# Plain fp32 products for queries, keys and values, five score banks in the last half of attention, and the second layer's choice of experts in three groups

## The chip, the core and the metric

The kernel runs on one core of a Trainium2 chip. A core has a matrix engine (TensorE, PE in the views, with its weight loads as PEld), VectorE (DVE), ScalarE (ACT), GpSimd (POOL) and a queue engine that starts transfers (SP); they run their own instruction streams and meet through semaphores. The metric is the time of one execution on the device in microseconds (us), the median of several.

## What is computed

Four layers, each added to its input x of 4 sequences x 512 tokens x 256 channels: a gated recurrent layer, a mixture of experts, attention with 16 heads of 16 channels, and the same mixture of experts again.

```python
x = x + recurrent(layernorm(x))
x = x + moe(layernorm(x))
# attention:
q, k, v = (x @ wq.T), (x @ wk.T), (x @ wv.T)          # (B, 16 heads, T, 16)
q, k, v = _l2norm(q), _l2norm(k), _l2norm(v)
scores = jnp.einsum('bhqd,bhkd->bhqk', q, k) * tau[0]
scores = jnp.where(causal, scores, -jnp.inf)
out = softmax(scores) @ v * nu[0]
# moe: 16 experts in 4 groups of 4; a group's score is the sum of its two best
scores = jax.nn.sigmoid(xf @ gate_w.T)
# two best groups, in them the two best experts, weights tw normalised to 1
out = shared + sum over e of combine[:, e] * (silu(xf @ w1[e]) @ w2[e])
```

## The kernel before

A tile is 128 tokens, 4 tiles a sequence (TT), 16 tiles in all. The kernel has four stages in a row: the recurrent layer, `moe("m1", 0)`, `attention()` and `moe("m2", 1)`. Each engine's stream is written out by hand.

**Experts (moe).** A token's row is sent to a region of DRAM for each of its two experts (`send_pool`, line 329, one indirect DMA on POOL for each tile and choice), and then pairs of tiles are read back, multiplied by their expert's weights (lines 1004 and 1036), and stored by indirect DMA. Which region a token goes to comes from the choice: `route_groups` and `route_experts` pick, `route_ranks` counts on DVE, `rank_pe` (line 303) makes ranks with three small matmuls, `slots_dve` turns them into addresses. A choice is made for a group of sequences, by `GROUPS`: in the first layer (0, 1) and (2, 3), in the second (0, 1, 2) and (3). The choice of the second layer's first group is made inside attention, that of the last group after it; SENT = 8 tiles are sent inside attention, the other 8 after it, by `late`.

**Attention** works on eight halves u (a sequence, and 8 of its 16 heads), each spread over slots: half u begins at slot g = 14 u, and the loop over g on every engine does whatever the lists G_... put at g - 14 u. In one half: products for queries, keys and values (G_QKV, slots 0 to 3, one 128-token tile each, line 1171 `split_product`), norms (DVE, POOL), transposes to qT and kT, scores of the queries to find row maxima (G_X, slots 14 to 24, two banks XB, maxima on DVE at line 1543), the maxima turned (G_NM, slot 26, line 1285) and sent by a DMA of SP into a row of qT (line 1157), scores again transposed (G_S, slots 29 to 40, a pair of heads' steps each, line 1236) into three banks SB, exponentials on ACT (line 1345), weighted sums (G_PV, slots 32 to 42, line 1317), turned back and divided (G_OUT). So three halves overlap. A pair of scores waits until the exponentials up to two before it have freed their bank (`c_p`).

The products are exact to about fp32 by splitting: ACT rounds x (turned by PE) to the format fp32r as `xTh` (line 1327), DVE subtracts to get the rest `xTl` (`low_x`, line 1508), the weights are split likewise during the first expert layer (ACT line 829, POOL line 808, from `stage_q`), and a product is three matmuls: high x high, low x high, high x low.

The second layer's work inside attention sits at slots named F_...: moments F_LN, transposes F_X, gate F_GATE (line 207, 16 columns each), then for the group of three sequences the choice at 124, 125, 126, ranks and slots at 130, scatters at 131 to 138. The loop ends at slot 142; the last half's maxima are slots 112 to 122, its transposed scores slots 127 to 138.

## Time and profile before

| | us |
|---|---|
| median of 3 runs | 821.62 |
| lowest, highest | 821.0, 822.93 |
| profiled execution, whole | 827.41 |
| its span, first to last instruction | 825.4 |
| recurrent layer, about | 0 to 115 |
| first expert layer, about | 115 to 270 |
| attention | 270 to 658.5 |
| second expert layer | 658.5 to 825 |
| busy: PE, DVE, ACT, POOL | 654.5, 495.0, 343.2, 309.5 |
| granted clock of PE, mean | 0.854 |

The rows below come from one profiled execution. Each instruction has a start and a duration; matmuls overlap in the records, so the distance of starts tells what one costs. A plain fp32 matmul shows as two records, an fp32r one or a transpose as one. The granted clock is 1.0 at 2.4 GHz and 0.5 at 1.2 GHz. A wait in brackets behind a row is the idle time of the engine ahead of it and what ended it.

### The profile page before, as it was taken

How to read it: one execution, taken by the hardware profiler on the slowest of the kernel's cores; microseconds unless marked ns; L12 is line 12 of the kernel's file. 1: busy time of each engine (PE TensorE's matmuls, PEld its weight loads, DVE VectorE, ACT ScalarE, POOL GpSimd, SP SyncE). 2: the span in 40 equal slices, each digit the busy share in tenths (PEclk: the TensorE clock that was granted, in tenths of full speed). 3: DMA queues.
4: the chain of work that ended last, by engine and by line, in shares of the span. 5: the costliest groups of instructions: out<-in, count | busy, mean ns of one | idle time of the engine just before them, and what ended most of it. 6: DMA issues, size and time to landing. Idle time of an engine off the chain costs nothing.

```text
span 825.4 us, 12757 instructions
## 1 busy us (share of the span) xinstructions
PE 654.5 (79%) x3844; PEld 466.6 (57%) x3844; DVE 495.0 (60%) x1295; ACT 343.2 (42%) x674; POOL 309.5 (37%) x549
## 2 busy tenths in 40 slices
PE   2999763889999057688889998899796868999960
PEld 1455563789999045454545555455443357999950
DVE  4677878544443458957767685737547258644426
ACT  2698820024343022245554665555443421343420
POOL 4234527805545302424334341515110743145450
PEclk9999965989999555679999899889957696999985
DMA  8000057444432536344344243333000273444228
GB/s 314 8 1 0 1 117 218 161 116 143 147 111 71 185 105 203 109 149 153 110 152 138 86 167 129 104 104 103 2 1 1 95 201 99 131 141 143 90 77 305
DMA packets 76333, 96.76 MB, mean 117 GB/s; under 512 B 6668, under 2 KB 66284, under 8 KB 76012
## 3 DMA queue, kind: packets, MB, share of 16 engines
q1 hardware_dynamic: 33228, 38.97, 16.4%
q10 hardware_dynamic: 35360, 35.93, 13.3%
q0 software_dynamic: 7680, 21.05, 7.3%
q8 instruction: 34, 0.56, 0.3%
q14 instruction: 31, 0.25, 0.1%
HBM read 34.61 MB, written 61.18 MB: 116 GB/s over the span
## 4 chain that ended last, share of the span: by engine, by line
PE 55%; DVE 16%; POOL 12%; issue 7%; ACT 5%; DMA 4%; SPq 1%; ACTq 0%; POOLq 0%; DVEq 0%
PE bank L1036 11%; PE bank L1004 8%; POOL xreg L333 7%; PE bank L654 6%; DVE nmx L1543 4%; PE bank L1209 4%; PE bank L1317 3%; PE bank L1268 3%; PE bank L1015 3%; PE bank L985 3%; DVE x_all L229 3%; PE bank L1236 3%; PE bank L695 2%; ACT pball L1345 2%; PE bank L1217 2%
## 5 line engine op out<-in xcount | busy, mean ns | idle before, releaser
L813 POOL DMA_INDIRECT ydst<-yo_m,idb_m x96 | 92.1, 959 | 126.2 <-ACT yo_m L856 84.6
L1543 DVE TENSOR_REDUCE nmx<-bank 128x1 f32<-128x512 f32 (+3 forms) x176 | 104.5, 635 | 52.9 <-PE bank L1217 40.6
L1345 ACT ACTIVATE pball<-bank 128x384 f32<-128x384 f32 (+1 forms) x192 | 90.5, 523 | 92.0 <-PE bank L1242 91.6
L1036 PE MATMUL bank<-w2m_m,uT_m 88*128 (+1 forms) x512 | 124.1, 387 | 0.0
L1036 PEld LDWEIGHTS bank<-w2m_m,uT_m 88*128 88x128 f32 x512 | 94.7, 195 | 11.1
L936 DVE SCALAR_TENSOR_TENSOR uu_m<-th_m,bank 128x352 f32<-128x352 f32 x64 | 33.3, 521 | 103.2 <-ACT th_m L850 103.0
L333 POOL DMA_INDIRECT xreg<-xnm,slot x64 | 63.8, 997 | 37.1 <-DVE slot L326 18.7
L850 ACT ACTIVATE th_m<-bank 128x352 f32<-128x352 f32 x64 | 29.7, 464 | 90.0 <-PE bank L1004 90.0
L1209 PE MATMUL bank<-kT,qT 64*128 64x128 f32 (+3 forms) x256 | 50.8, 448 | 20.0 <-DVE nmx L1543 20.0
L1004 PE MATMUL bank<-w1m,xgt_m 128*128 x384 | 65.2, 313 | 0.0
L856 ACT ACTIVATE yo_m<-bank 128x512 f32<-128x512 f32 x48 | 28.7, 597 | 80.3 <-PE bank L1036 80.3
L1004 PEld LDWEIGHTS bank<-w1m,xgt_m 128*128 128x128 f32 x384 | 57.6, 190 | 0.1
L1209 PEld LDWEIGHTS bank<-kT,qT 64*128 64x128 f32 x256 | 24.7, 218 | 54.3 <-DVE nmx L1543 37.4
L1236 PE MATMUL bank<-qT,kT 64*128 64x128 f32 (+3 forms) x256 | 49.9, 429 | 5.2 <-ACT pball L1345 2.9
L1317 PE MATMUL bank<-pball,vx 128*32 128x128 f32 (+3 forms) x512 | 53.4, 520 | 0.1
L1458 POOL TENSOR_TENSOR stq<-raw,stq 128x128 fp32r<-128x128 f32 x32 | 14.7, 459 | 92.3 <-ACT stq L1381 92.3
L944 DVE COPY uT_m<-bank 88x512 f32<-88x512 f32 x64 | 43.5, 680 | 2.0 <-PE bank L1015 2.0
L1015 PE MATMUL bank<-ident,uu_m 128*88 128x128 f32 x256 | 40.1, 281 | 5.0 <-DVE uT_m L944 2.8
L1444 POOL TENSOR_TENSOR nrt<-nry 128x48 f32<-128x48 f32 x42 | 11.9, 282 | 85.4 <-DVE nry L1565 83.2
L1268 PE MATMUL bank<-ident,stq 128*128 128x128 f32 x128 | 25.2, 329 | 22.1 <-POOL stk L1458 21.8
L1595 DVE CAST kT<-bank 128x512 fp32r<-128x512 f32 x32 | 22.1, 689 | 33.7 <-PE bank L1268 33.5
L1236 PEld LDWEIGHTS bank<-qT,kT 64*128 64x128 f32 x256 | 24.1, 206 | 30.0 <-ACT pball L1345 15.2
(244 smaller groups left out, 1301.8 us busy)
## 6 DMA issues: line engine op xcount, KB each, us to landing
xreg<-zrow ACTq DMA_DIRECT2D x34, 1032.0 KB, 5.4
xg_m<-xreg SPq DMA_DIRECT2D x96, 129.0 KB, 2.1
w2m_m<-w SPq DMA_DIRECT2D x2, 2816.0 KB
pball<-ydst SPq DMA_DIRECT2D x16, 256.0 KB, 5.0
gy_m<-ydst SPq DMA_DIRECT2D x16, 256.0 KB, 4.4
w1m<-w SPq DMA_DIRECT2D x2, 1496.0 KB, 9.6
xreg<-zrow SPq DMA_DIRECT2D x16, 129.0 KB, 3.1
x_all<-x SPq DMA_DIRECT2D x4, 512.0 KB, 9.0
```

Source lines behind the costliest of these rows:

```text
L333: pool.indirect_dma_start(out=xreg[turn], out_offset=bass.IndirectOffsetOnAxis(ap=slot[k][:, t:t + 1], axis=0), in_=xm[:, t, :], in_offset ...
L654: last = pe.matmul(bank, wa[:, kk, mat * L + m * P:mat * L + (m + 1) * P], src[:, kk, :], start=(kk == 0), stop=(kk == KD - 1))
L813: pool.indirect_dma_start(out=ydst, out_offset=bass.IndirectOffsetOnAxis(ap=idb[p % NID][:, i:i + 1].bitcast(U32), axis=0), in_=yo[p % NY] ...
L1004: ins = pe.matmul(eZ[i % 2][:, k * H:(k + 1) * H], rows, w1m[:, kk, cols], start=(kk == 0), stop=(kk == KD - 1))
L1015: ins = pe.transpose(eU[0:HB, (k * 2 + m) * P:(k * 2 + m + 1) * P], uu[i % 2][:, k * H + m * HB:k * H + (m + 1) * HB], ident[:, :])
L1036: ins = pe.matmul(eY[i % 2][:, k * D:(k + 1) * D], uT[i % 2][:, k, m, :], w2f[:, cols], start=(m == 0), stop=(m == 1))
L1209: last = pe.matmul(XB[k % 2][:, j * w:(j + 1) * w], qT[u % 3][rows_of(h), h // 2, qt * P:(qt + 1) * P], kT[u % 3][rows_of(h), h // 2, 0:w] ...
L1236: pe.matmul(SB[seq[k] % 3][:, c:c + w], kT[u % 3][rows_of(h), h // 2, j * P:(j + 1) * P], qT[u % 3][rows_of(h), h // 2, j * P:], start=(j ...
L1268: last = pe.transpose(bank[:, j * P:(j + 1) * P], rows[:, j, :], ident[:, :])
L1317: last = pe.matmul(PV[i * VC:(i + 1) * VC, j * P:], vx[u % 3][:, j, grp * HG + i, :], pb[v % 2 * HG + i][:, c:c + w], start=(j == 0), stop ...
L1345: act.activation(pb[v % 2 * HG + 2 * pair_ + k][:, 0:w], SB[n % 3][:, 0:w], ACT.Exp).then_inc(c_p, 1)
L1543: dve.tensor_reduce(nmx[u % 2][:, h % 2, h // 2:h // 2 + nh, qt], XB[k % 2][:, 0:nh * (qt + 1) * P].rearrange("p (h w) -> p h w", h=nh), A ...
```

## The change

Three things. First, x and the weights are no longer split: ACT copies the turned x to `xT` in fp32, the weights are loaded straight into `wqkv`, a product is one plain fp32 matmul; `low_x`, `split_product`, `stage_q` and the two instructions on the weights are gone. Second, in the last half the transposed scores go round five banks (SB and XB) in place of three, with the wait set accordingly. Third, the second layer's choice has three groups, (0, 1), (2), (3): that of 8 tiles is cut in parts and put at slots 110 to 122, its ranks at 126 and its scatters at 127 to 134; that of sequence 2 is made in one piece at slot 127 with its ranks at 139; the gate of sequence 2 moves from slot 123 to 125. After attention the same 16 scatters remain.

```diff
@@ -32,7 +32,9 @@
 NTILE = 2 * NPAIR
 NROW = NT * P * TOPK
 DW = D + 2
-GROUPS = (((0, 1), (2, 3)), ((0, 1, 2), (3,)))
+GROUPS = (((0, 1), (2, 3)), ((0, 1), (2,), (3,)))
+NG = [len(gs) for gs in GROUPS]
...
@@ -122,8 +124,8 @@
         count_dve, count_pool = Count(), Count()
 
         xm = sb("xnm", [P, NT, DW])
-        wqkv = [sb(f"wqkv{i}", [P, KD, 3 * D], F32R) for i in range(2)]
-        q_in, q_hi, q_lo = (sem(n) for n in ("q_in", "q_hi", "q_lo"))
+        wqkv = sb("wqkv", [P, KD, 3 * D])
+        q_in = sem("q_in")
...
-        def route_groups(dve, turn, g):
+        def route_groups(dve, turn, g, parts=range(4)):
...
+            if 0 in parts:
+                dve.wait_ge(m_exp, turn * B + GROUPS[turn][g][-1] + 1)
+                link(dve.tensor_scalar(flat, flat, 1.0, None, ALU.add))
+                link(dve.reciprocal(flat, flat))
...
+            if 2 in parts:
...
+        def route_experts(dve, turn, g, parts=range(2 * TOPK)):
...
+            q = NG[0] * turn + g
+            old, new = (base[g - 1] if g else ebase), base[g]
...
-                    stage_q = sbm("stage_q", [P, KD, 3 * D])
...
-                late = [tiles_of(turn, g)[0] for g in range(2)]
-                late = [range(late[0].start if turn == 0 else SENT, late[0].stop), range(late[1].start, late[1].stop)]
+                late = [range(tiles_of(turn, g)[0].start, tiles_of(turn, g)[0].stop) for g in range(NG[turn])]
+                if last:
+                    late[0] = late[0][SENT:]
...
-                            sp.dma_start(stage_q[:, kk, :], w_qkv[kk * P:(kk + 1) * P, :]).then_inc(q_in, 16)
+                            sp.dma_start(wqkv[:, kk, :], w_qkv[kk * P:(kk + 1) * P, :]).then_inc(q_in, 16)
...
-                    for g in range(2):
+                    for g in range(NG[turn]):
                         send_pool(pool, turn, g, late[g])
-                    if turn == 0:
-                        pool.wait_ge(q_hi, 1)
-                        pool.tensor_tensor(wqkv[1][:, :, :], stage_q[:, :, :], wqkv[0][:, :, :].bitcast(F32), ALU.subtract).then_inc(q_lo, 1)
...
-                        act.wait_ge(q_in, 16 * KD)
-                        act.activation(wqkv[0][:, :, :], stage_q[:, :, :], ACT.Copy).then_inc(q_hi, 1)
...
-                            for g in range(turn, 2):
+                            for g in range(turn, NG[turn]):
                                 route_weights(dve, turn, g)
...
-                xTh = sbc("xTh_c", [P, KD, T], F32R)
-                xTl = sbc("xTl_c", [P, KD, T], F32R)
+                xT = sbc("xT_c", [P, KD, T])
...
-                F_GATE = [g + TT + 4 for g in F_LN]
-                F_GROUP, F_EXPERT, F_RANKS, F_RANK, F_WEIGHTS = 124, 125, 126, 130, 136
-                F_SEND = [131 + t for t in range(SENT)]
+                F_GATE = [68, 96, 125]
+                F_GROUP, F_EXPERT = [110, 111, 113, 114], [116, 117, 119, 120]
+                F_RANKS, F_RANK, F_CHOICE, F_WEIGHTS = 122, [126, 139], 127, 130
+                F_SEND = [127 + t for t in range(SENT)]
+
+                N_LAST = NS * HG * (NHALF - 1)
+
+                def score_bank(n):
+                    return SB[n % 3] if n < N_LAST else banks[(n - N_LAST) % 5]
...
-                    def split_product(o, a, b, start, stop):
-                        pe.matmul(o, a[0], b[0], start=start, stop=False)
-                        pe.matmul(o, a[1], b[0], start=False, stop=False)
-                        return pe.matmul(o, a[0], b[1], start=False, stop=stop)
...
-                        bank = t_use("xt", b, kk, c_xtl, KD * b + kk + 1)
+                        bank = t_use("xt", b, kk, c_xtk, KD * b + kk + 1)
...
-                    pe.wait_ge(q_lo, 1)
+                    pe.wait_ge(q_in, 16 * KD)
...
                             v, pair_ = divmod(i, 2)
                             grp, js = STEPS[v]
                             seq = [NS * HG * u + HG * v + 2 * pair_ + k for k in range(2)]
-                            if seq[1] >= 3:
+                            if u == NHALF - 1:
+                                pe.wait_ge(c_p, max(N_LAST, seq[1] - 4))
+                            elif seq[1] >= 3:
                                 pe.wait_ge(c_p, seq[1] - 2)
...
-                                    pe.matmul(SB[seq[k] % 3][:, c:c + w], kT[u % 3][rows_of(h), h // 2, j * P:(j + 1) * P],
+                                    pe.matmul(score_bank(seq[k])[:, c:c + w], kT[u % 3][rows_of(h), h // 2, j * P:(j + 1) * P],
...
                             for kk in range(KD):
-                                last = split_product(bank[:, 0:3 * HW], (xTh[:, kk, tok], xTl[:, kk, tok]),
-                                                     (wqkv[0][:, kk, cols], wqkv[1][:, kk, cols]), kk == 0, kk == KD - 1)
+                                last = pe.matmul(bank[:, 0:3 * HW], xT[:, kk, tok], wqkv[:, kk, cols], start=kk == 0, stop=kk == KD - 1)
                             last.then_inc(c_qkv, 1)
...
-                        for b in GROUPS[1][0]:
+                        for b in range(EARLY):
...
-                        if g == F_RANK:
-                            rank_pe(pe, 1, 0, t_use("fr", 0, 0, m_tot, 3))
+                        if g in F_RANK:
+                            i = F_RANK.index(g)
+                            rank_pe(pe, 1, i, t_use("fr", i, 0, m_tot, NG[0] + i + 1))
...
-                        act.activation(xTh[:, kk, :], TB[t_bank["xt", b, kk]][:, :], ACT.Copy).then_inc(c_xth, 1)
+                        act.activation(xT[:, kk, :], TB[t_bank["xt", b, kk]][:, :], ACT.Copy).then_inc(c_xtk, 1)
...
-                                act.activation(pb[v % 2 * HG + 2 * pair_ + k][:, 0:w], SB[n % 3][:, 0:w], ACT.Exp).then_inc(c_p, 1)
+                                act.activation(pb[v % 2 * HG + 2 * pair_ + k][:, 0:w], score_bank(n)[:, 0:w], ACT.Exp).then_inc(c_p, 1)
...
-                    def low_x(b, kk):
-                        dve.wait_ge(c_xth, KD * b + kk + 1)
-                        dve.tensor_tensor(xTl[:, kk, :], TB[t_bank["xt", b, kk]][:, :], xTh[:, kk, :].bitcast(F32),
-                                          ALU.subtract).then_inc(c_xtl, 1)
...
-                        for kk in range(KD):
-                            b = seq_after(g, G_XT + kk)
-                            if b is not None:
-                                low_x(b, kk)
-
-                        for b in GROUPS[1][0]:
+                        for b in range(EARLY):
                             if g == F_LN[b]:
                                 dve.wait_ge(c_upd, 4 * (b + 1))
                             if F_LN[b] <= g < F_LN[b] + TT:
                                 moments_rows(dve, [b * TT + g - F_LN[b]])
-                        if g == F_GROUP:
-                            route_groups(dve, 1, 0)
-                        if g == F_EXPERT:
-                            route_experts(dve, 1, 0)
+                        if g in F_GROUP:
+                            route_groups(dve, 1, 0, [F_GROUP.index(g)])
+                        if g in F_EXPERT:
+                            route_experts(dve, 1, 0, [F_EXPERT.index(g)])
                         if g == F_RANKS:
                             route_ranks(dve, 1, 0)
-                        if g == F_RANK:
-                            slots_dve(dve, 1, 0, TB[t_bank["fr", 0, 0]])
+                        if g in F_RANK:
+                            i = F_RANK.index(g)
+                            slots_dve(dve, 1, i, TB[t_bank["fr", i, 0]])
+                        if g == F_CHOICE:
+                            chain_of_picks(dve, 1, 1)
                         if g == F_WEIGHTS:
                             route_weights(dve, 1, 0)
```

What that does to the order. PE, the first tile of products of attention, `wqkv` being the weights and `xTh`, `xTl` the parts of x; before:

```order
L1172 MATMUL bank<-wqkv,xTh_c 128x384
L1173 MATMUL bank<-wqkv,xTl_c 128x384
L1174 MATMUL bank<-wqkv,xTh_c 128x384
L1172 MATMUL bank<-wqkv,xTh_c 128x384
L1173 MATMUL bank<-wqkv,xTl_c 128x384
L1174 MATMUL bank<-wqkv,xTh_c 128x384
```

After, the first four tiles in one row (the rows behind it, kept, turn queries and keys):

```order
L1259 MATMUL bank<-wqkv,xT_c 128x384 x8
L1271 MATMUL bank<-ident,stq 128x128 x4
L1271 MATMUL bank<-ident,stk 128x128 x4
L1271 MATMUL bank<-ident,stq 128x128 x4
L1271 MATMUL bank<-ident,stk 128x128 x4
```

Twenty-four matmuls of the first four tiles became eight. PE again, slots 123 to 126: the gate (`gw`), the turned maxima (`nmx`), weighted sums (`pball`); before:

```order
L207 MATMUL bank<-gw,xt 128x16 x8
L1236 MATMUL bank<-qT,kT 128x256 x2
L1236 MATMUL bank<-qT,kT 128x128 x2
L1242 MATMUL bank<-maskTb,identb 128x2x128 x2
L1285 MATMUL bank<-ident,nmx 32x128
L1317 MATMUL bank<-pball,vx 32x384 x4
L1317 MATMUL bank<-pball,vx 32x256 x4
```

After, with the ranks of the first 8 tiles (`took`, `excl`, `incl`):

```order
L1288 MATMUL bank<-ident,nmx 32x128
L1321 MATMUL bank<-pball,vx 32x384 x4
L209 MATMUL bank<-gw,xt 128x16 x8
L316 MATMUL bank<-took,ust 128x128
L317 MATMUL bank<-excl,onesb 128x128
L318 MATMUL bank<-incl,onesb 128x16
L1321 MATMUL bank<-pball,vx 32x256 x4
```

The gate went behind the turned maxima, and ranks of 8 tiles stand ahead of the last half's first scores; those of 12 tiles stood four slots later. DVE, around slots 122 to 124 before (maxima `nmx`, then the choice on `score`, 12 tiles in one piece):

```order
L1543 TENSOR_REDUCE nmx<-bank 128x1 x2
L1603 CAST nmT<-bank 32x128
L246 TENSOR_SCALAR score<-score 128x192
L247 RECIPROCAL score<-score 128x192
L248 TENSOR_TENSOR gcmp<-score 128x48x2
```

After, slots 113 to 115, parts of the choice of 8 tiles between maxima:

```order
L1540 TENSOR_REDUCE nmx<-bank 128x2 x2
L1613 RECIPROCAL rden<-bank 128x16
L1616 SCALAR_TENSOR_TENSOR osum<-bank,nub,rden 128x256
L263 TENSOR_TENSOR gcmp<-gsum 128x128
L264 TENSOR_TENSOR gcm<-gsum 128x128
L265 TENSOR_TENSOR gcm<-gcm,tri 128x128
L266 TENSOR_TENSOR gcmp<-gcmp,gcm 128x128
L1540 TENSOR_REDUCE nmx<-bank 128x2 x2
L268 TENSOR_REDUCE gbest<-gcmp 128x32
L269 TENSOR_SCALAR gbest<-gbest 128x32
L270 TENSOR_TENSOR score<-score,gbest 128x128
L1540 TENSOR_REDUCE nmx<-bank 128x1 x2
```

The choice moved from behind all maxima to between them.

## Rows read from the trace of the kernel before

**Rows 1.** Busy by stretch: us, PE, PEld, DVE, ACT, POOL, clock, DMA share, GB/s.

```profile
292.00:590.00 298.00, 248.71 (x1654) 151.10 (x1655) 201.17 (x467) 148.91 (x335) 98.81 (x285) 0.85 0.39 125
590.00:658.50 68.50, 56.13 (x358) 25.12 (x356) 34.17 (x86) 28.89 (x60) 17.75 (x22) 0.68 0.08 26
658.50:697.50 39.00, 28.72 (x148) 25.16 (x148) 28.83 (x89) 6.52 (x14) 19.36 (x22) 0.82 0.56 151
```

**Rows 2.** Timeline of PE: start, us, line, operation, count; long products and qkv products.

```profile
45.08 7.13 PE L654 MATMUL bank<-xT,wa 128*128 128x512 f32 x16 [0.88 <-ACT xT L485]
...
292.85 0.52 PE L1172 MATMUL bank<-wqkv,xTh_c 128*128 128x384 f32 x1
293.17 0.52 PE L1173 MATMUL bank<-wqkv,xTl_c 128*128 128x384 f32 x1
...
401.06 0.42 PE L1172 MATMUL bank<-wqkv,xTh_c 128*128 128x384 f32 x1
...
402.20 0.60 PE L1278 MATMUL bank<-ident,xt 128*128 128x128 f32 x4
```

**Rows 3.** Timeline of PE behind the fourth half's first tile of products.

```profile
399.77 0.50 PE L1209 MATMUL bank<-kT,qT 64*128 64x256 f32 x4 [1.40 <-DVE nmx L1543]
```

**Rows 4.** Work removed, by timeline and by groups of lines, and PE behind it.

```profile
414.69 0.68 DVE L1508 TENSOR_TENSOR xTl_c<-bank,xTh_c 128x512 fp32r<-128x512 f32 x1
...
416.61 0.50 PE L1209 MATMUL bank<-kT,qT 64*128 64x512 f32 x2 [1.03 <-DVE nmx L1543]
...
L808 POOL TENSOR_TENSOR wqkv<-stage_q_m,wqkv 128x1536 fp32r<-128x1536 f32 x1 | 3.4, 3429 | 0.0
...
L829 ACT ACTIVATE wqkv<-stage_q_m 128x1536 fp32r<-128x1536 f32 x1 | 1.5, 1476 | 0.0
```

**Rows 5.** Timeline: the gate of sequence 2, and the maxima's DMA.

```profile
621.21 1.86 PE L207 MATMUL bank<-gw,xt 128*128 128x16 f32 x16
...
624.22 1.38 SPq L1157 DMA_DIRECT2D qT<-nmT  x2
```

**Rows 6.** Waits of PE from 625 to 658.5: us in total, times, longest.

```profile
PE bank L308 <- DVE excl L292: 3.5, 1, 3.5
...
PE bank L1236 <- ACT pball L1345: 2.9, 6, 0.6
...
PE bank L1236 <- DMA qT<-nmT: 1.6, 1, 1.6
```

**Rows 7.** Busy and granted clock by stretch, columns as in rows 1.

```profile
565.50:571.00 5.50, 5.14 (x42) 2.05 (x41) 4.76 (x13) 2.62 (x6) 4.51 (x15) 1.00 0.58 192
...
598.50:619.00 20.50, 20.28 (x99) 8.63 (x100) 10.08 (x23) 9.06 (x19) 2.44 (x5) 0.51 0.00 1
...
625.50:629.00 3.50, 1.64 (x15) 0.87 (x11) 3.22 (x13) 1.68 (x3) 0.00 (x0) 1.00 0.02 5
629.00:653.00 24.00, 18.02 (x93) 6.74 (x91) 11.66 (x35) 9.41 (x20) 10.48 (x11) 0.50 0.14 50
653.00:658.50 5.50, 3.07 (x34) 1.41 (x34) 1.16 (x3) 2.02 (x5) 4.11 (x5) 1.00 0.27 96
```

**Rows 8.** Timeline: choices, scatters and the roots of sequence 3.

```profile
624.12 0.24 DVE L246 TENSOR_SCALAR score<-score 128x192 f32<-128x192 f32 x1
...
635.72 0.26 DVE L292 TENSOR_TENSOR excl<-incl,took 128x192 bf16<-128x192 bf16 x1
...
640.37 1.12 POOL L333 DMA_INDIRECT xreg<-xnm,slot  x1 [2.90 <-DVE slot L326]
...
659.57 0.96 POOL L333 DMA_INDIRECT xreg<-xnm,slot  x1 [0.31 <-issue]
...
660.61 0.23 POOL L174 TENSOR_SCALAR mvare<-mmv 128x4 f32<-128x4 f32 x1
...
671.63 0.18 DVE L246 TENSOR_SCALAR score<-score 128x64 f32<-128x64 f32 x1
...
678.73 0.19 DVE L292 TENSOR_TENSOR excl<-incl,took 128x64 bf16<-128x64 bf16 x1
```

More of the change, by code:

```diff
@@ L139, in hybrid_kernel @@
         wtop = [sb(f"wtop{k}", [P, NT]) for k in range(2)]
-        took, incl, excl = ([[sb(f"{name}{turn}{g}", [P, E, TT * len(GROUPS[turn][g])], BF16) for g in range(2)]
+        took, incl, excl = ([[sb(f"{name}{turn}{g}", [P, E, TT * len(GROUPS[turn][g])], BF16) for g in range(NG[turn])]
                              for turn in range(2)] for name in ("took", "incl", "excl"))
         place = sb("place", [P, E * NT])
-        base = [sb(f"base{i}", [P, E]) for i in range(2)]
+        base = [sb(f"base{i}", [P, E]) for i in range(max(NG))]
         slotf = sb("slotf", [P, NT])
@@ L274, in route_experts @@
                 of = rest if k else rows
[L275 to L283 removed]
+                if 2 * k in parts:
+                    link(dve.tensor_reduce(top[k][:, mine], of, AX_X, ALU.max))
+                    link(dve.tensor_tensor(eq, of, top[k][:, mine].unsqueeze(2).broadcast_to(wide), ALU.is_equal))
+                    link(dve.tensor_tensor(eq, eq, revs, ALU.mult))
+                if 2 * k + 1 in parts:
+                    link(dve.tensor_reduce(codes[k], eq, AX_X, ALU.max))
+                    link(dve.tensor_tensor(pick[k][:, mine, :], revs, codes[k].unsqueeze(2).broadcast_to(wide), ALU.is_equal))
+                    if k == 0:
+                        link(dve.scalar_tensor_tensor(out=rest.rearrange("p t e -> p (t e)"),
+                                                      in0=pick[0][:, mine, :].rearrange("p t e -> p (t e)"), scalar=-2.0,
+                                                      in1=rows.rearrange("p t e -> p (t e)"), op0=ALU.mult, op1=ALU.add))
         def route_ranks(dve, turn, g):
@@ L1396, in _ @@
                                 high_x(b, kk)
-                        for b in GROUPS[1][0]:
+                        for b in range(EARLY):
                             if g in (F_NORM[b], F_NORM[b] + 1):
@@ L1470, in _ @@
                             root(b)
-                        for b in GROUPS[1][0]:
+                        for b in range(EARLY):
                             if g == F_LN[b] + TT - 1:
@@ L1634, in _ @@
                             normal(b)
-                        for kk in range(KD):
-                            b = seq_after(g, G_XT + kk)
-                            if b is not None:
-                                low_x(b, kk)
-                        for b in GROUPS[1][0]:
+                        for b in range(EARLY):
                             if g == F_LN[b]:
```

80 lines of the change are left out of this document (33 added, 47 removed).

## The prediction

> **What bounds the kernel now.** I read the table of stretches first [rows 1]. From 292 to 590 us TensorE (PE) is busy 248.7 of 298 us and VectorE (DVE) 201.2: this is attention in full swing, PE the bound, with DVE close behind in the steps where it takes maxima. From 590 to 658.5 PE is busy 56.1 of 68.5 at a granted clock of 0.68: the end of attention, where PE waits and runs much of the time at 1.2 GHz. From 658.5 to 697.5 nothing of the change is in play; it is one chain (moments, root, normalisation, gate, choice, eight rows of scatters, landing) that starts when attention's last sum is written. So two numbers decide: what the new products add to 292 to 590, and by how much attention's end moves up from 658.5. Then I read single products [rows 2], PE's waits behind them [rows 3], and, for the end, the waits [rows 6], the clock by stretch [rows 7] and the order of events [rows 5, 8].
>
> **Products for queries, keys, values.** There are 32 tiles of them, four in each of eight halves; each tile has 2 x 3 matmuls of 384 columns now, 2 plain ones after. At full clock a tile takes 402.20 - 401.06 = 1.14 us from its first matmul to PE's next instruction, at half clock a matmul starts 0.32 us after the one before it, so 1.92 us a tile [rows 2]. A plain fp32 product shows as two records: 16 records of 512 columns take 7.13 us, 0.4375 each with 0.13 over, that is 0.85 ns a column, so one of 384 columns costs 0.327 us a record [rows 2]. A tile has four such: 1.31 us. Six matmuls at half of 0.32 us would be 0.96 and take 1.14, so the present tile has 0.18 of start-up and slower loading; longer matmuls hide the loading, and I leave the new tile 0.07 of it (an estimate): 1.38 us. The difference is +0.24 us at full clock and 4 x 0.655 - 1.92 = +0.70 us at half.
>
> The Trainium skill ("FP8 and Floating Point Precision", TensorE Precision Notes) says that true fp32 takes four passes through the array. The rows agree: two records of 0.4375 us are four times 512 columns at 2.4 GHz. By passes alone a tile would go from six to eight of 0.16 us, +0.32 us; the six now take 0.19 each with their start-up, which is why the rows give 0.24. By the page the sum would be 2.6 us worse; I use the rows.
>
> Which tiles pass it on? By half: the first (half clock; its start moves up by 0.75, the 0.69 us subtraction of the low part and its hand-over; 16 records at 0.655 and then 0.327 where the clock rose at 298): +0.7. The second: two tiles at half clock, one of them and the two others in front of waits of PE for maxima: +0.7. The third: two half, two full: +1.9. The fourth: the first tile stands before a 1.40 us wait [rows 3], the other three pass it: +0.7. Fifth +1.0, sixth +1.0, seventh +0.7 (one tile before a wait for a DMA), eighth (one tile at half clock) +1.4. Sum +8.1.
>
> Removed on DVE: eight subtractions, 0.69 us each. Two are in the first half (counted). The other six stand in two steps after every second half: the one at 414.69 ends 0.4 us after PE had the next scores ready, and PE then waits 1.03 us for the maxima [rows 4]; without the pair that wait shrinks by 0.6. Two such places, and 0.2 at the third, where the clock was low: -1.4. **Body: +8.1 - 1.4 = +6.7 us.** From below, if DVE absorbs half of the full-clock tiles: +3. From above, if nothing absorbs: 23 x 0.24 + 9 x 0.70 = +11.8.
>
> Also removed: POOL's subtraction of the low weights, 3.43 us, and ACT's rounding copy, 1.48 us, in the first expert layer [rows 4]. Behind them stand POOL's stores of results and ACT's first tanh; the layer waits for scattered rows until 167 us, and the copy ends long before. I cost them at nothing; if POOL's were in the way, -3.4.
>
> **The end of attention.** Between 625 and 658.5 PE's matmuls wait 3.5 us for the choice's ranks, 2.9 us for exponentials to free one of three score banks, and 1.6 us for the row of maxima to land in qT [rows 6]. (a) The ranks: DVE does the whole choice for 12 tiles in one piece from 624.12 to 635.98 [rows 8], and PE, in order, holds the rank products in front of the first weighted sum. Now the choice for 8 tiles is spread over slots 110 to 122, and the choice of the next 4 (7.3 us by 671.63 to 678.92 [rows 8]) starts at slot 127 while its ranks are wanted only at 139. The wait goes: -3.5. (b) Five banks: PE may run four exponentials ahead instead of two: -2.9. (c) The gate of sequence 2, 16 records in 1.9 us, stood between the last scores and the row of maxima, whose DMA was issued at 624.22 [rows 5]; it now stands behind and fills the wait: -1.6 (the 1.9 us of work stays). Together -8.0.
>
> Against it: slots 113 to 122 alternate maxima and choice on DVE. Choice for 8 tiles is about 9.6 us (my estimate, midway between 11.9 for 12 tiles and 7.3 for 4 [rows 8]). From 598.5 to 619 DVE is busy 10.1 of 20.5 us [rows 7], so the parts there are covered; the two parts at slots 113 and 114, where PE waits for DVE, delay it by some 1.2 and 0.2 us: +1.4. If the cover fails everywhere, +5.
>
> **What is late next: the clock or POOL.** PE is at half clock from 629 to 653, busy 18.0 of 24, after 1.64 busy of 3.5 us [rows 7]. Without those waits it has work throughout; in 565.5 to 571, with the same kinds of matmul and 5.14 of 5.5 us busy, it stayed at full clock [rows 7]. At full clock PE has about 15 us of work from the first score and ACT 12; attention would end near 646. But then POOL decides: 16 scatters take 640.37 to 660.53, 20.2 us, and the roots of sequence 3 at 660.61 are behind them [rows 8]. In the new order they can start when 8 tiles have slots: row of maxima near 624.0 (1.0 earlier without the gate, 1.4 later by the ripple), weighted sum 0.8, gate 1.8, ranks 0.3, slots 2.4, hand-over 0.8: 630.3. With one addition of 0.7 they end at 651.2, against 660.6: **end -9.4 us**, ripple included. If the clock falls as before, -8.0 + 1.4 = -6.6.
>
> Three groups instead of two after attention: the same 16 scatters, the same chain of 4 tiles; the weights of one group more are five tiny operations in a stage that PE fills. Nothing.
>
> **Sum.** The profiled execution took 827.41 us (span 825.4), the median is 821.62; I apply differences to the median. Forecast: +6.7 - 9.4 = -2.7, **818.9 us**, chance 0.38, its own range 816.5 to 821.
>
> **Rivals.** *The clock falls in the new end too*, once PE waits again for an exponential: only the waits are saved. +6.7 - 6.6 = +0.1, 821.7 us, chance 0.22. For it: from 598.5 to 619 PE was busy 20.3 of 20.5 us and yet held at 0.51 [rows 7], so work alone did not raise the clock there. The Trainium skill ("TensorE: Matmul & The Clock Gate", What's actually happening) has it that activity releases the throttle; this stretch speaks against it for such matmuls, and I give the forecast no more than 0.38 for that reason. *Slower: the sparse gate products and the 1.4 us ripple bring half clock from before the first score to the end.* The place is 622 to 627, where 16-column gate products now come right ahead of the scores. PE is busy 22.7 us of 625.5 to 658.5, 4.7 of it at full clock; all at half is 27.4, with gate 3.6 and the last evacuation 2.5 it is 33.5 + 1.4 against 33.0: +1.9 and +6.7, 830.2 us, chance 0.10. It decides if the clock is at 0.5 when the first score starts. *The banks do not help*: the exponentials write four buffers per pair of steps, so ACT waits for weighted sums instead and the 2.9 us stay, with the clock low: +6.7 - 3.7 = +3.0, 824.6 us, chance 0.15. *The products are cheap*: DVE's waits and the freed DVE time take half of the price, +3.0 - 9.4 = -6.4, 815.2 us, chance 0.15; waits of PE for maxima like the one in [rows 3] are for it.
>
> **Range and chances.** 814.5 to 826.5 us keeps all but the slow clock case and the far ends. About 0.2% (1.6 us) is what a measurement of this kernel tells from no change. Faster: 0.28 of the forecast, 0.15, 0.03 of the first rival: 0.46. Same: 0.09 + 0.13 + 0.03: 0.25. Slower: 0.01 + 0.06 + 0.10 + 0.12: 0.29.
>
> **What would show it.** A tile of products of 1.38 us at full clock, start to next start; the same eight half-starts in sum 6 to 7 us later at 590; no wait of PE for ranks after 625; the gate inside the DMA's wait; granted clock over 0.8 between the first score of the last half and attention's end; POOL's last scatter of the first eight tiles near 651 plus the body's shift, and the roots of sequence 3 right behind it. I am wrong if the last half's exponentials still pace PE, if a stretch at 1.2 GHz comes or goes elsewhere (each few us of it are worth 1 to 2), or if a plain product costs other than four 0.16 us passes.

## The result, and the profile after

The changed kernel takes 814.57 us (median of 7 runs, 812.59 to 818.24) against 821.62 us: ratio 0.990, 95% interval 0.9870 to 0.9929, so 7.05 us or 0.9% faster by the medians and 8.2 by the ratio. I had forecast 818.9: the sign was right, the size was not.

Single executions spread with the mean granted clock: 11 of 110 of the kernel before took 812 to 816.2 us, at a clock of 0.876 to 0.884, the others 818.8 to 828.5, and 17 of 31 of the changed kernel took 811 to 816.3, the others up to 823.5, so that a difference of two medians can lie 4 us off the ratio; both are given where they differ.

The table of stretches of the kernel after, cut at four events: the first half's first score work, the last half's, the roots of sequence 3, and the last row of scatters. The columns are those of [rows 1].

```profile
core 0: us, PE busy (x) PEld busy (x) DVE busy (x) ACT busy (x) POOL busy (x), PEclk, DMA share, GB/s
320.27:590.90 270.63, 238.11 (x1541) 126.34 (x1541) 181.00 (x417) 140.30 (x315) 94.50 (x277) 0.89 0.35 119
590.90:649.31 58.41, 49.08 (x372) 24.13 (x369) 41.69 (x131) 28.02 (x60) 19.53 (x24) 0.83 0.11 37
649.31:679.42 30.11, 23.28 (x120) 20.81 (x120) 20.55 (x67) 6.04 (x13) 16.68 (x19) 0.81 0.64 166
679.42:812.80 133.38, 102.94 (x640) 94.23 (x638) 66.94 (x208) 38.53 (x74) 46.97 (x49) 0.90 0.46 145
```

The same stretches of the kernel before, from the trace of [rows 1] and cut at the same events:

```profile
320.30:589.82 269.52, 233.67 (x1598) 138.02 (x1598) 183.79 (x421) 140.36 (x315) 94.92 (x277) 0.88 0.36 119
589.82:660.61 70.79, 58.38 (x376) 27.33 (x373) 36.07 (x95) 29.35 (x61) 19.48 (x24) 0.69 0.09 29
660.61:690.71 30.10, 21.73 (x110) 19.02 (x109) 20.42 (x67) 5.59 (x12) 16.67 (x19) 0.77 0.63 168
690.71:825.40 134.69, 105.12 (x643) 96.31 (x641) 66.26 (x203) 38.55 (x74) 46.97 (x49) 0.89 0.46 144
```

The body of attention is 1.1 us longer, not 6.7. The next stretch is 12.4 us shorter; before, it ran at a clock of 0.69. A profile is one execution, and this one of before was 5.8 us above its median; two more follow below.

Three readings of the kernel after answer to [rows 2], [rows 5, 6] and [rows 8]. First, TensorE's timeline around one tile of products, as in [rows 2]:

```profile
401.47 1.51 PE L1259 MATMUL bank<-wqkv,xT_c 128*128 128x384 f32 x4
402.82 0.60 PE L1281 MATMUL bank<-ident,xt 128*128 128x128 f32 x4
```

A plain tile takes 1.35 us to PE's next start; I had said 1.38. Second, the end: the row of maxima, the gate, the ranks and the first scores in PE's timeline, then PE's waits from 620 to 650 us:

```profile
621.89 0.27 PE L1288 MATMUL bank<-ident,nmx 128*32 128x128 f32 x1
622.88 1.96 PE L209 MATMUL bank<-gw,xt 128*128 128x16 f32 x16
624.68 0.22 PE L316 MATMUL bank<-took,ust 128*128 128x128 bf16 x1
624.91 0.86 PE L1321 MATMUL bank<-pball,vx 128*32 128x256 f32 x16
626.92 0.79 PE L1240 MATMUL bank<-qT,kT 64*128 64x512 f32 x2 [1.15 <-DMA qT<-nmT]
```

```profile
PE bank L1240 <- DMA qT<-nmT: 1.1, 1, 1.1
PE bank L1240 <- ACT pball L1349: 0.5, 1, 0.5
```

The gate (L209) and even the ranks (L316) stand between the turned row of maxima and its landing, so they cost nothing; the wait of 3.5 us for the ranks is gone, and of the 2.9 us for exponentials [rows 6] 0.5 is left. Third, GpSimd's timeline: its first and last scatter of the first eight tiles, and the roots.

```profile
628.11 1.12 POOL L341 DMA_INDIRECT xreg<-xnm,slot  x1 [9.89 <-DVE slot L334]
...
647.92 0.96 POOL L341 DMA_INDIRECT xreg<-xnm,slot  x1 [0.30 <-issue]
649.31 0.23 POOL L176 TENSOR_SCALAR mvare<-mmv 128x4 f32<-128x4 f32 x1 [0.43 <-DVE mmv L164]
```

The scatters end at 648.9 and the roots start at 649.31: GpSimd and attention are level, as forecast.

### The profile page after: what moved, and what is told of

Same layout as the page of the kernel before. It is cut to its first block, busy times and chain, and to the rows that moved or that the text cites. A ratio compares the mean times of both kernels' runs of the same rounds, so it can differ in the third digit from the quotient of the medians.

```text
span 812.8 us, 12676 instructions
## 1 busy us (share of the span) xinstructions
PE 650.6 (80%) x3783; PEld 449.5 (55%) x3783; DVE 497.2 (61%) x1330; ACT 340.8 (42%) x673; POOL 305.4 (38%) x546
## 4 chain that ended last, share of the span: by engine, by line
PE 58%; DVE 14%; POOL 9%; issue 6%; ACT 5%; DMA 5%; SPq 1%; ACTq 0%; POOLq 0%; DVEq 0%
PE bank L1038 11%; PE bank L1006 8%; PE bank L662 6%; POOL xreg L341 5%; PE bank L1259 4%; PE bank L1211 4%; PE bank L1321 4%; DVE nmx L1540 3%; PE bank L1240 3%; PE bank L1271 3%; PE bank L1017 3%; PE bank L987 3%; DVE x_all L231 3%; PE bank L703 2%; ACT pball L1349 2%
## 5 line engine op out<-in xcount | busy, mean ns | idle before, releaser
L1006 PE MATMUL bank<-w1m,xgt_m 128*128 x384 | 65.2, 313 | 0.0
L1259 PE MATMUL bank<-wqkv,xT_c 128*128 128x384 f32 x128 | 55.2, 564 | 0.7 <-ACT xT_c L1331 0.7
L1321 PE MATMUL bank<-pball,vx 128*32 128x128 f32 (+3 forms) x512 | 49.1, 483 | 0.0
L1240 PE MATMUL bank<-qT,kT 64*128 64x128 f32 (+3 forms) x256 | 46.6, 401 | 1.8 <-DMA qT<-nmT 1.1
L1448 POOL TENSOR_TENSOR nrt<-nry 128x48 f32<-128x48 f32 x42 | 11.3, 270 | 90.1 <-DVE nry L1562 87.9
L1271 PE MATMUL bank<-ident,stq 128*128 128x128 f32 x128 | 24.9, 326 | 20.8 <-POOL stk L1462 20.5
```

The source lines that it names most:

```text
L1006: ins = pe.matmul(eZ[i % 2][:, k * H:(k + 1) * H], rows, w1m[:, kk, cols], start=(kk == 0), stop=(kk == KD - 1))
L1240: pe.matmul(score_bank(seq[k])[:, c:c + w], kT[u % 3][rows_of(h), h // 2, j * P:(j + 1) * P], qT[u % 3][rows_of(h), h // 2, j * P:], start ...
L1259: last = pe.matmul(bank[:, 0:3 * HW], xT[:, kk, tok], wqkv[:, kk, cols], start=kk == 0, stop=kk == KD - 1)
L1271: last = pe.transpose(bank[:, j * P:(j + 1) * P], rows[:, j, :], ident[:, :])
L1321: last = pe.matmul(PV[i * VC:(i + 1) * VC, j * P:], vx[u % 3][:, j, grp * HG + i, :], pb[v % 2 * HG + i][:, c:c + w], start=(j == 0), stop ...
```

## The experiments

In each comparison "before" is the kernel before in the same series on the same chip. The numbers in brackets behind a time are its ratio to before and the ratio's 95% interval. "The end" is everything but the products: five banks, three groups, the gate.

**Halves of the change.** Products alone is the kernel before with this edit and what hangs on it:

```
-    pe.matmul(o, a[0], b[0]); pe.matmul(o, a[1], b[0]); pe.matmul(o, a[0], b[1])
+    pe.matmul(bank[:, 0:3 * HW], xT[:, kk, tok], wqkv[:, kk, cols])
-    low_x(b, kk)                       # and the two operations on the weights
```

> The kernel before with only the products for queries, keys and values in plain fp32; three score banks, two groups, the gate and the choice as before. Theory A, my prediction's step: the body grows by 6.7 us, so 821.6 + 6.7 = 828.3 us. Theory B: the price is hidden by PE's waits for VectorE, and the trace of after bears it out (the last half's first score work starts at 590.90 against 589.82 us, 1.1 later): 821.6 + 1.1 = 822.7 us, between 821.5 and 824. Tile from first to next start 1.35 to 1.5 us at full clock in both.

829.44 us against 822.88, ratio 1.0084 (1.0053 to 1.0115): +6.6 by the medians. That is my price, not theory B's. But its profile doesn't show it in the body (270.8 us in the table below, 269.1 for the mean of three profiles of before), and the profiled execution, 824.95, was 4.5 us below the kernel's median.

The end alone is the changed kernel with that edit undone.

> The changed kernel with the products put back to three of rounded halves (low parts, rounding and subtraction included): the end alone. Theory A: the change's -7.05 us is +6.7 of products and -13.8 of the end, so 807.9 us. Theory B: the products cost about 1.1, so 814.6 - 1.1 = 813.5 us, between 811 and 815. My prediction's end of -9.4 alone would give 812.2, which A excludes and B allows.

814.36 us, ratio 0.991 (0.9884 to 0.9936): -8.5. The two halves add up to -1.9, not to -7.05: theory A fails here, as B failed with the products alone. So both and the whole ran again on one chip:

> The changed kernel again, on one chip with its two halves, since the first runs of them don't add up: products alone +6.9 us (4.4 to 9.5), end alone -7.4, both -7.05. If products cost +6.9 wherever they stand, both together give the end alone + 6.9; if the first runs were chance, both come to the end alone + 2 to 4 us (the profiled halves of attention before 590 us differ by 4: 590.90 against 586.64); if the end hides them, both equal the end alone.

> Products alone again. Additive theory: before + 6.9 us again and both - end alone equal to that. Chance theory: before + 2 to 4 us. Interaction: before + 6.9, and both - end alone near 0.

> The end alone again. Additive: before - 13.8 us. Chance: before - 9 to - 11. Interaction: before - 7.4 again.

Against 821.72: both 814.09 (0.9954, 0.9913 to 0.9994), products 827.55 (1.0109, 1.0055 to 1.0163), end 817.40 (0.9973, 0.9934 to 1.0012). By the ratios that is -3.8, +9.0 and -2.2 us. The interaction is there again either way: products cost 5.8 us (9.0) beside the old end, and beside the new one the kernel with them is no slower than the one without. (The expectation's 586.64 us for the end alone fits no event of its traces: its last half starts at 579.94 and 583.62.) The stretches of the end alone, first profile:

```profile
318.38:579.94 261.56, 226.56 (x1597) 134.47 (x1597) 184.83 (x423) 140.39 (x315) 95.36 (x277) 0.91 0.36 123
579.94:642.68 62.74, 53.53 (x385) 26.57 (x381) 42.37 (x132) 28.61 (x61) 19.45 (x23) 0.81 0.13 37
642.68:675.63 32.95, 23.47 (x107) 21.14 (x108) 20.02 (x66) 5.70 (x12) 16.70 (x20) 0.74 0.51 146
675.63:810.30 134.67, 104.23 (x638) 95.25 (x636) 66.96 (x208) 38.55 (x74) 46.97 (x49) 0.90 0.45 144
```

Its body is 9 us shorter than that of the kernel after, but 4.3 us of this are given back up to the roots and 2.8 behind them. Where, its timelines of VectorE, GpSimd and TensorE show (and after them TensorE's in the kernel after):

```profile
639.09 0.38 DVE L164 BATCH_NORM_AGGREGATE mmv<-mstats 128x2 f32<-128x6 f32 x4
641.65 0.96 POOL L341 DMA_INDIRECT xreg<-xnm,slot  x1 [0.30 <-issue]
642.68 0.23 POOL L176 TENSOR_SCALAR mvare<-mmv 128x4 f32<-128x4 f32 x1
646.82 1.97 PE L189 MATMUL bank<-ident,xnm 128*128 128x128 f32 x8 [5.99 <-ACT xnm L184]
648.58 2.56 PE L1013 MATMUL bank<-w1m,xt 128*128 128x176 f32 x8
```

```profile
653.44 1.09 PE L189 MATMUL bank<-ident,xnm 128*128 128x128 f32 x8 [1.48 <-ACT xnm L184]
654.37 1.36 PE L1006 MATMUL bank<-w1m,xt 128*128 128x176 f32 x8
```

The moments are done at 639.47, the roots stand 3.2 us behind the sixteenth scatter, TensorE is idle for 6 us, and the chain behind then runs at 1.2 GHz: the same eight transposes 1.97 us for 1.09, the same eight matmuls of the expert layer 2.56 for 1.36.

**Parts of the change, added or undone.**

```
# p3 and p4 also set the wait on c_p to match: five banks, seq[1] - 4; three, seq[1] - 2
p3 (in before)  + return SB[n % 3] if n < N_LAST else banks[(n - N_LAST) % 5]
p4 (in after)   - return SB[n % 3] if n < N_LAST else banks[(n - N_LAST) % 5]
                + return SB[n % 3]
p5 (in after)   + dve.tensor_tensor(xTd[:, kk, :], TB[...], xT[:, kk, :], ALU.subtract)
r4 (in after)   - F_GATE = [68, 96, 125]
                + F_GATE = [68, 96, 123]
r5 (in after)   - F_GROUP, F_EXPERT = [110, 111, 113, 114], [116, 117, 119, 120]
                + F_GROUP, F_EXPERT = [124], [125]
                # ranks 130, first send 131, choice of sequence 2 at 131 (was 127)
```

> The kernel before with only the five score banks in the last half. By my prediction's step PE's 2.9 us of waits for exponentials go: -2.9, 818.7 us, and more if the clock stays up between 629 and 653. Rival, banks do not help, since the choice in one piece holds PE at the ranks: 821.6 us, the wait for exponentials moves into the ranks' wait or into ScalarE's wait for weighted sums.

824.85 us against 822.88, ratio 1.0021 (0.9999 to 1.0043). Banks alone bring nothing that shows: attention ends 64.0 us after the last half's start, but GpSimd's scatters still start at 636.3, and the roots, at 656.46, wait 4.7 us for them.

> The changed kernel with three score banks throughout the last half, all else changed. If the banks carry the high clock of 633.5 to 647 us, the clock falls again and 814.6 + 2.9 to + 6 us = 817.5 to 820.6. If POOL's sixteen scatters (628.1 to 648.9 us in the trace of after) set the end whatever PE does, and 1 to 3 us more of PE stay beneath them: 814.6 to 815.6 us.

820.73 us against 822.88 (0.9985, 0.9962 to 1.0008), -2.1, where the changed kernel has -7.05 to -7.6: the banks carry some 5 us once the choice is spread (2.6 to 7 by the ratios). Its profile has 63.4 us from last half to roots, and TensorE waits 3.3 us for exponentials. It also has a stretch of 17 us at 1.2 GHz there; the changed kernel has one of 7 us in two profiles, but also 17 us in a third (q0, 61.9 us to the roots), so this one profile doesn't say how much of the 5 us is waits and how much is clock.

> The changed kernel with VectorE's eight subtractions of the low parts of x kept as dead work (0.69 us each, their result goes nowhere, and the transposes' bank is held until they are done). My prediction's step: their removal is worth 1.4 us plus 0.75 at the start of attention, so the changed kernel + 2.1 us. Rival, that VectorE's relief is what hides the price of the products: + 4 us or more. Rival, nothing: VectorE waits for TensorE in these steps, + 0 to 0.8.

822.52 us, 8.4 above the changed kernel on that chip (7.2 by the ratios). Its profiled run (815.55) was its quickest and shows only a part, in the body:

```profile
318.69:592.54 273.85, 239.85 (x1541) 126.89 (x1542) 184.41 (x423) 140.32 (x315) 94.45 (x277) 0.89 0.35 117
```

3.3 us more than the changed kernel's 270.6. My -1.4 for six subtractions and 0.75 for the first pair were too small; the other 5 us this trace doesn't explain. The dead work also holds the bank of the transposes, so it isn't the subtractions' time alone that is tested.

> The changed kernel with the second choice's first eight tiles in one piece after the row of maxima (slots 124 to 126, ranks at 130, first scatters at 131), as before the change but for eight tiles instead of twelve; five banks, gate and products as changed. By my prediction's step (a) PE's wait for ranks comes back in part, 1 to 3.5 us, and GpSimd's scatters start some 6 us later, so the roots of sequence 3 wait for them: the changed kernel + 4 to + 8 us. If the spread of the choice does nothing: + 0 to 1.

825.74 us against 824.73 (1.0026, 1.0001 to 1.005), +1.0: some 8 to 8.5 us slower than the changed kernel stands to before. PE's waits from 615 to 655 us and the stretch from the last half to the roots:

```profile
PE bank L316 <- DVE excl L300: 3.2, 1, 3.2
```

```profile
588.76:652.67 63.91, 51.12 (x385) 24.92 (x381) 41.90 (x133) 28.47 (x61) 19.48 (x24) 0.86 0.14 39
```

The ranks' wait is back, the sixteen scatters start 6.5 us later after the last half's start (43.7 against 37.2), and the roots wait 4.6 us for them. Without the spread of the choice the whole gain is gone; without the five banks (p4) most of it is.

> The changed kernel with the gate of sequence 2 back at slot 123, ahead of the row of maxima. By my prediction's step (c): + 1.6 us. Rival: GpSimd's scatters or the clock set the end whatever the scores' start: 0 to + 0.5; the clock's phase could make it + 3.

816.36 us against 824.73 (0.9902, 0.9868 to 0.9936), -8.4: undoing the gate's move costs nothing that shows. Attention ends 53.6 us after the last half's start, but the roots still come at 58.3, behind the scatters.

**GpSimd taken out of the way.** An edit of one number in the end alone (v1, c1, d1) and in the changed kernel (v2, d2): two tiles' four scatters go behind the roots. c2 is the changed kernel as it is, with eight tiles sent.

```
-        SENT = 8
+        SENT = 6
```

> The end alone (products of rounded halves), with the rows of six tiles of sequences 0 and 1 sent during attention instead of eight; the other two tiles' four scatters follow behind the roots of sequence 3, where GpSimd has some 8 us of pause before the last tiles' slots. Theory P, GpSimd's scatters bound the end: in the profiles of the end alone the roots of sequence 3 wait 3.2 us for the sixteenth scatter (moments done 639.47, root 642.68; 643.16 and 646.37 again) while TensorE has nothing, and the chain behind runs at 1.2 GHz (8 transposes 1.97 us, 1.09 in the trace of after), 2.8 us more from root to last scatter. Then this is the end alone - 4 to - 6 us. Rival: the clock falls in that pause all the same and only the wait goes: - 3.2. Rival: the four scatters behind hold up the last tiles' scatters: 0 or slower.

> The changed kernel with six tiles sent during attention instead of eight. Theory P: there GpSimd is free 0.4 us (first look) and 3.9 us (second) before the roots, nothing waits for it, so 0 +- 1 us against the changed kernel. If it gains as much as the end alone does, P is wrong and something else makes the gain.

813.03 (0.9869, 0.9833 to 0.9904) and 813.46 us (0.9873, 0.9841 to 0.9904), against 824.73. In the profiles theory P holds: the roots no longer wait for a scatter, and from the last half to the last scatter the end alone takes 85.4 us instead of 95.7. But its body is 8.6 us longer than p2's, with the same code, so that little of it shows against p2's 814.36. For the changed kernel P had 0 +- 1 us; by the medians it came out some 4 us better against before than without the edit. The size of the difference between the two needed more runs, and the kernel before more profiles (b1 and b2, one execution each):

> The kernel before, one more look. If my step on the products is right, its body takes 262 to 265 us with about 50 us at 1.2 GHz, and attention's end 64 to 69. If the products are nearly free, the body takes 269 to 270 us again.

> The same, a third look: 262 to 265 us of body against 269 to 270.

> The end alone with six tiles sent during attention, again, beside the changed kernel on one chip. If the products keep a price of 5 to 7 us where GpSimd does not hide it: the changed kernel - 5 (808 to 810 where that takes 814). If the clock takes it back: within 1.5 us of the changed kernel.

> The changed kernel a third time: 814 us, 7 to 8 us below before (first look -7.05, second -7.6 by the medians).

> The end alone with six tiles sent, beside both with six on one chip. If the products' price of 5 to 7 us shows once GpSimd hides nothing: 5 us or more below the other. If the clock's distribution eats it: within 1.5 us of it.

> The changed kernel with six tiles sent. First look 11.3 us below before by the medians. If sending six instead of eight helps here too, 3 to 4 us below the changed kernel's usual 7.5 below before; if GpSimd was not the bound here, 7 to 8 below.

c1 810.26 and c2 816.43 us against 823.96 (0.9853, 0.9809 to 0.9897; 0.9942, 0.9905 to 0.9978). d1 810.09 and d2 816.86 against 822.81 (0.9887, 0.9827 to 0.9946; 0.9950, 0.9907 to 0.9992). The changed kernel with six tiles sent is -5.95 us to before this time, where its first series had -11.3: the mean of the two, -8.6, is near the -7.05 to -7.6 with eight, as P has it, but neither series lies within P's 1 us.

b1 took 824.22 and b2 819.89. Their bodies, 270.4 and 267.5 us with 64 and 61 us at 1.2 GHz, decide against my step on the products, which wanted 262 to 265 with about 50. The stretches of b2 and of c1:

```profile
318.32:585.80 267.48, 232.85 (x1598) 137.46 (x1598) 184.49 (x421) 140.51 (x315) 95.63 (x277) 0.89 0.36 120
585.80:651.05 65.25, 51.56 (x382) 25.06 (x378) 36.44 (x95) 29.11 (x61) 19.47 (x24) 0.82 0.11 34
651.05:683.21 32.16, 22.68 (x101) 20.38 (x102) 20.01 (x66) 5.70 (x12) 16.70 (x19) 0.68 0.55 153
683.21:817.80 134.59, 105.31 (x643) 96.55 (x642) 66.23 (x203) 38.55 (x74) 47.10 (x49) 0.89 0.46 144
```

```profile
320.23:589.89 269.66, 234.37 (x1597) 138.40 (x1598) 184.59 (x423) 140.37 (x315) 95.00 (x277) 0.88 0.35 119
589.89:644.80 54.91, 46.55 (x372) 23.32 (x369) 41.78 (x131) 27.92 (x60) 15.72 (x20) 0.89 0.10 32
644.80:675.25 30.45, 23.31 (x121) 20.85 (x121) 20.88 (x67) 6.05 (x13) 20.56 (x23) 0.81 0.63 176
675.25:808.40 133.15, 102.80 (x639) 94.11 (x637) 66.88 (x208) 38.55 (x74) 47.14 (x49) 0.90 0.46 145
```

All profiled executions, cut at the same events (us; "1.2 GHz" is the time of the body at that level, counted in slices of half a microsecond, good to about 2 us). "Body" is from the first half's first score work to the last half's, "to roots" from there to the roots of sequence 3, then the chain to the last row of scatters:

| kernel | to first scores | body | 1.2 GHz | to roots | to last scatter | rest | span |
|---|---|---|---|---|---|---|---|
| before | 320.3 | 269.5 | 63 | 70.8 | 30.1 | 134.7 | 825.4 |
| before, b1 | 319.7 | 270.4 | 64 | 65.3 | 32.4 | 134.4 | 822.1 |
| before, b2 | 318.3 | 267.5 | 61 | 65.2 | 32.2 | 134.6 | 817.8 |
| changed | 320.3 | 270.6 | 57 | 58.4 | 30.1 | 133.4 | 812.8 |
| changed, q0 | 321.1 | 270.6 | 58 | 61.9 | 30.1 | 132.7 | 816.4 |
| changed, c2 | 319.2 | 270.4 | 54 | 58.3 | 30.1 | 133.0 | 811.0 |
| products alone, p1 | 320.6 | 270.8 | 55 | 65.3 | 32.1 | 134.4 | 823.1 |
| products alone, q1 | 318.0 | 270.7 | 54 | 70.8 | 32.6 | 134.3 | 826.4 |
| end alone, p2 | 318.4 | 261.6 | 47 | 62.7 | 33.0 | 134.7 | 810.3 |
| end alone, q2 | 320.4 | 263.3 | 53 | 62.7 | 32.9 | 132.8 | 812.1 |
| banks alone, p3 | 321.3 | 264.4 | 54 | 70.7 | 32.7 | 134.5 | 823.6 |
| end, six sent, v1 | 319.0 | 270.2 | 66 | 55.0 | 30.4 | 133.0 | 807.6 |
| end, six sent, c1 | 320.2 | 269.7 | 65 | 54.9 | 30.4 | 133.2 | 808.4 |
| end, six sent, d1 | 319.7 | 267.8 | 61 | 56.7 | 30.4 | 134.2 | 808.8 |
| changed, six sent, v2 | 321.3 | 270.6 | 58 | 62.0 | 30.4 | 134.8 | 819.1 |
| changed, six sent, d2 | 319.0 | 270.4 | 53 | 58.1 | 30.4 | 133.2 | 811.0 |
| three banks, p4 | 319.2 | 270.5 | 55 | 63.4 | 30.1 | 134.7 | 817.9 |
| dead low parts, p5 | 318.7 | 273.9 | 62 | 58.3 | 30.1 | 132.7 | 813.6 |
| gate ahead, r4 | 320.1 | 270.6 | 55 | 58.3 | 32.1 | 134.7 | 815.7 |
| choice in one, r5 | 318.3 | 270.5 | 53 | 63.9 | 32.6 | 134.4 | 819.7 |

Read down the column of the body. With plain products it is 270.4 to 270.8 us in ten profiles without dead work; with rounded halves it lies anywhere from 261.6 to 270.4, longer the longer TensorE ran at 1.2 GHz. A line through the eight of these profiles other than d1 gives 264.1 us at 53 and 266.6 at 58 (an estimate); d1, 267.8 at 61, lies within 0.3 of it. Then the column to the last scatter: 30.1 to 30.5 in all eleven profiles in which the roots waited for no scatter, 32.1 to 33.0 in all nine in which they did. And the column to the roots, in the six profiles with the old end or only its banks changed: three times 65.2 or 65.3 us, three times 70.7 or 70.8.

## Why the prediction was right or wrong

**The tile, +0.24 us.** Right: 1.35 us against the 1.38 forecast, 0.21 more than before. Most tiles stand before other work and go from 1.24 to 1.44 us, +0.20; one at half clock went from 2.22 us (before, at 357.9 us) to 2.86 (after, at 358.8), +0.64 for the +0.70 forecast.

**The body, +6.7 us. This is the step that failed**, as a term of the sum. The mean of three profiles is 269.1 us before and 270.5 after, +1.4, and the start of attention came 0.7 later rather than 0.75 earlier (a mean of three each, which spread by 2 us): +2.1 in all. At equal time at 1.2 GHz the table gives 270.5 against 264.1 to 266.6, +3.9 to +6.4, not far from my number; but the kernel before spends 61 to 64 us of its body at 1.2 GHz and the changed one 54 to 58. I had priced each tile at the clock that one profile of before showed there, and let nothing else move. That the clock is what gave most of the price back is argued from this line and tested by no run; why the body fell short of +6.7 stays open beyond it. My rival "the products are cheap" (815.2 us, chance 0.15) had the size, and that was in part luck: it left the end at -9.4 and the rest at nothing. The freed VectorE time that it named was worth up to 3.3 us of body (with the bank held) and not 1.4; that TensorE's waits for maxima absorbed the rest was not shown.

**The price did not vanish, it was hidden.** Beside the old end the products cost 6.6 and 5.8 us. Beside the end alone they cost nothing, since that kernel loses 3.2 us at the roots behind GpSimd and 2.8 in the chain that follows: 6.0, the size of the price. With that loss taken away (six tiles sent) the rounded products are 6.2 us (c1 against c2, which sends eight) and 6.8 us (d1 against d2) faster than the plain ones, 7.3 and 5.2 by the ratios; a third pair, v1 and v2, showed 0.4, with 4 and 6 runs. So the interaction is shown, its size in two of three pairs.

Where the price sits is less plain. From the first scores to the roots the five profiles of the end alone (p2, q2, v1, c1, d1) take 324.3 to 326.0 us, the five of the changed kernel (with eight or six sent) 328.4 to 332.6. Of this difference, 5.3 us by the means, the bodies of v1, c1 and d1 show only 0.3 to 2.7; the rest comes behind the last half's start, where neither kernel has a product for queries, keys and values left (the last one starts 24 to 26 us before it). There v1, c1 and d1 have 12 to 17 us at 1.2 GHz up to the roots, the changed kernel 19 to 30. So most of the price, as the profiles show it, is a difference in the pattern of the clock behind the products and not their own work; what sets that pattern no run shows. And in the profiles the end alone with eight sent is still 2.2 us ahead by the mean spans (811.2 against 813.4), while the medians have it between 1.5 ahead and 3.3 behind: both of its profiled executions were quicker than its medians, by 1.9 and 3.2 us.

**The end, -9.4 us.** To the roots three profiles of before have 70.8, 65.3 and 65.2 us, of the changed kernel 58.4, 61.9 and 58.3: -7.6 by the means. (a) The ranks: right, and more than a wait of TensorE. The choice in one piece costs 8 us, since the scatters start 6.5 us later. (b) The banks: 2.4 of the 2.9 us went, worth nothing alone and some 5 with the choice spread. (c) The gate: its 1.6 us are on no path; GpSimd sets the roots either way (58.3 us with the gate at either place). The 1.4 us ripple from the parts at slots 113 and 114 was not measured by itself. "What is late next" was named rightly: GpSimd. I had the sixteenth scatter end at 651.2 us, 61.4 after the last half's start; it ended at 58.0. (The terms of that sum give 630.1 for the first scatter, not 630.3.)

That -9.4 came near was partly luck. It was counted from the one profile of before with 70.8 us; from the 65.2 of the other two the same 61.4 would have been -3.8. What tells these profiles apart is the stretch of [rows 7] at 1.2 GHz from 598.5 to 619. The same place in b1 ran at 0.92:

```profile
598.70:619.10 20.40, 19.12 (x149) 9.50 (x149) 11.16 (x26) 11.90 (x27) 2.45 (x5) 0.92 0.00 1
```

In q1, where it came again, the end took 70.8 us again. The changed kernel has 10.3 us at 1.2 GHz in that place in all three profiles.

**Behind the roots, forecast at nothing, was -3.0 us.** To the last scatter 31.6 before and 30.1 after by the means, the rest 134.6 and 133.0. In two of three profiles of before the roots waited 1.8 and 1.9 us for scatters and the first transposes of the chain then ran at 1.2 GHz (1.97 us for eight). The one profile that I had is the one in which they did not wait. Why the rest is 1.5 us shorter is open; other kernels have both values. Together: +2.1 - 7.6 - 3.0 = -8.5 us, which is what the profiled spans have (821.8 to 813.4), against -7.05, -7.6 and -7.5 by the medians and -8.2, -3.8 and -4.8 by the ratios. My 0.2% for what a measurement tells from no change was too fine as well: the intervals of the ratio are 0.2 to 0.6% to either side.

**The clock.** The first rival (the clock falls in the new end too) did not come true as put: from 633.5 to 647 TensorE ran at full clock, where the kernel before was at half clock from 629 to 653 [rows 7]:

```profile
626.90:633.50 6.60, 6.58 (x28) 2.60 (x28) 4.48 (x19) 3.81 (x8) 4.59 (x5) 0.51 0.17 60
633.50:647.00 13.50, 11.09 (x111) 5.13 (x107) 8.31 (x35) 8.07 (x18) 10.15 (x12) 1.00 0.29 103
```

The slower rival, half clock throughout, did not come either. Low stretches stayed, though: 7 us behind the DMA's wait in the profile above, 17 in q0. Up to the roots the two differ in nothing else of the clock, and q0 takes 3.5 us more.

The Trainium skill ("TensorE: Matmul & The Clock Gate", What's actually happening) has it that activity releases the throttle. I doubted this by [rows 7], and two more windows bear the doubt out. The end alone, second profile, then the kernel after, in the same work of the last half:

```profile
595.00:615.50 20.50, 20.01 (x98) 8.59 (x98) 12.86 (x35) 9.45 (x20) 2.44 (x5) 0.50 0.00 1
```

```profile
596.00:606.00 10.00, 8.39 (x38) 3.19 (x36) 8.51 (x23) 3.92 (x8) 0.72 (x1) 0.50 0.00 1
```

TensorE is busy 20.0 of 20.5 us and stays at 1.2 GHz in the one; in the other it is busy 8.4 of 10 and is then back at 2.4. What sets the length of such a stretch is left open. What makes the body of the kernel before spend more time at 1.2 GHz than that of the changed one is open too.

**Better than both.** The new end with the old products and six tiles sent: 813.03, 810.26 and 810.09 us in three series, 11.7, 13.7 and 12.7 below before, ratios 0.9869, 0.9853 and 0.9887. By the ratios it is 10.8, 12.1 and 9.3 below. It takes a wait of 3.2 us and 2.8 us of slow chain out of the end alone by moving four scatters into a pause of GpSimd.

## What to carry to other kernels

When two halves of a change touch one clocked engine, do not add their prices: test the halves alone, and look for the queue that becomes level with the critical one, because behind it a gain upstream is thrown away and a loss is hidden. Ask of the engine that does side work in order (here sixteen scatters of 1.27 us each before the roots) by when it must have begun. And take several profiled executions before pricing a stage: the one of before that I had held 5.5 us of the end that the two later ones did not. Where single executions spread by more than the gain, as here, give the ratio with its interval beside the medians.

## What the runs showed of the hardware

- An idle spell of TensorE can cost more than itself. Where the roots waited 1.5 to 4.7 us for scatters, the chain to the last scatter took 32.1 to 33.0 us; where they waited for none, 30.1 to 30.5. The first eight transposes of the chain took 1.97 us in all nine profiles with a wait, with TensorE idle 4.3 to 7.5 us ahead of them, and 1.09 or 1.10 in the other eleven, with 1.3 to 3.0 us idle.
- The same body code, with rounded products, took 261.6 to 270.4 us in nine profiles, with 47 to 66 us at 1.2 GHz. With plain products, for which TensorE is busy 2 to 5 us more than in the three profiles of before, the body kept within 0.4 us.
- In every profile here the indirect scatters on GpSimd come 1.27 us apart (0.96 each and 0.30 of issue), but for one or two of the steps between them with 1.3 to 1.9 us.
